# Hypernetwork products by pieces of 256 columns, their copies on ScalarE alone, and other front work between them

**Trace summary.** How to read it: one execution, slowest core, us unless ns; L and a number is a source line. 1 busy time by engine, 2 the same in 40 slices (tenths; PEclk the granted TensorE clock), 3 DMA queues, 4 the chain that set the end, 5 groups by cost and what they waited for, 6 DMA issues and landing times.

```text
span 198.9 us, 3896 instructions
## 1 busy us (share of the span) xinstructions
PE 177.7 (89%) x1321; PEld 89.9 (45%) x1321; DVE 148.8 (75%) x274; ACT 134.8 (68%) x301; POOL 56.9 (29%) x153
## 2 busy tenths in 40 slices
PE   0699889999999998989989898999999999999940
PEld 0345756545343334443433333454456755745420
DVE  2768558987668998787888989469947733499984
ACT  2030566999778676987869888767845466688890
POOL 8997100077110110111103111107300232011662
PEclk9999999999999999999999999999999999999985
DMA  4999707795996000000000000000000000000002
GB/s 140 364 393 340 226 3 225 224 238 180 301 227 145 0 7 2 1 4 3 2 5 2 4 1 3 5 3 0 3 0 2 0 0 3 0 0 0 2 3 107
DMA packets 7822, 15.76 MB, mean 79 GB/s; under 512 B 1210, under 2 KB 3194, under 8 KB 7546
## 3 DMA queue, kind: packets, MB, share of 16 engines
q1 hardware_dynamic: 7546, 15.37, 25.8%
q0 software_dynamic: 256, 0.13, 0.3%
HBM read 10.68 MB, written 4.72 MB: 77 GB/s over the span
## 4 chain that ended last, share of the span: by engine, by line
PE 66%; DVE 22%; ACT 4%; issue 3%; DMA 2%; POOL 0%; SPq 0%; DVEq 0%; ACTq 0%; POOLq 0%
PE bank L763 12%; DVE maxes L1492 11%; PE bank L733 10%; PE bank L995 7%; PE bank L843 6%; PE bank L721 6%; PE bank L544 5%; PE bank L969 3%; DVE hyper L1497 2%; DMA hyper<-in_L_cond_Wdd 2%; PE bank L744 2%; PE bank L814 2%; PE bank L645 1%; PE bank L623 1%; PE bank L556 1%
## 5 line engine op out<-in xcount | busy, mean ns | idle before, releaser
L1492 DVE TENSOR_REDUCE maxes<-bank 128x2 f32<-128x1024 f32 x64 | 77.1, 1223 | 13.4 <-PE bank L721 13.3
L1268 ACT ACTIVATE probs<-bank 128x512 f32<-128x512 f32 x128 | 68.8, 599 | 15.7 <-PE bank L733 12.6
L733 PE MATMUL bank<-Qst,Kst 64*128 64x512 f32 x128 | 43.5, 463 | 0.0
L763 PE MATMUL bank<-probs,Vst 128*32 128x256 f32 (+1 forms) x448 | 39.2, 421 | 3.0 <-DVE hyper L1497 2.9
L721 PE MATMUL bank<-Kst,Qst 64*128 64x512 f32 x128 | 39.8, 451 | 0.9 <-DVE maxes L1492 0.7
L733 PEld LDWEIGHTS bank<-Qst,Kst 64*128 64x128 f32 x128 | 18.7, 184 | 22.6 <-ACT probs L1268 14.4
L414 POOL CAST max_split<-maxes 128x8 fp32r<-128x8 f32 x16 | 3.0, 189 | 58.2 <-DVE maxes L1492 58.2
L721 PEld LDWEIGHTS bank<-Kst,Qst 64*128 64x128 f32 x128 | 15.9, 184 | 6.5 <-DVE maxes L1492 5.4
L763 PEld LDWEIGHTS bank<-probs,Vst 128*32 128x32 f32 x448 | 9.0, 107 | 20.5 <-ACT probs L1268 12.6
L422 POOL COPY Vst<-spare 128x36 f32<-128x36 f32 x32 | 6.6, 218 | 31.8 <-PE bank L763 31.8
L995 PE MATMUL bank<-up_T,hT 128*128 128x512 f32 x32 | 14.9, 599 | 0.0
(11 more groups left out here) (204 smaller groups left out, 273.8 us busy)
## 6 DMA issues: line engine op xcount, KB each, us to landing
hyper<-in_L_cond_Wdd SPq DMA_DIRECT2D x4, 512.0 KB, 5.9
hyper<-in_L_cond_Wdu SPq DMA_DIRECT2D x4, 512.0 KB, 8.2
kept_rows<-Qst SPq DMA_DIRECT2D x8, 256.0 KB, 4.0
kept_rows<-hyper SPq DMA_DIRECT2D x8, 256.0 KB, 3.2
Qst<-kept_rows SPq DMA_DIRECT2D x2, 512.0 KB, 7.8
Kst<-kept_rows SPq DMA_DIRECT2D x2, 512.0 KB, 7.9
Qst<-kept_rows SPq DMA_DIRECT2D x2, 320.0 KB, 4.3
Kst<-kept_rows SPq DMA_DIRECT2D x2, 320.0 KB, 6.0
```

Of the source, the lines that this page charges most:

```text
L733: pe.matmul(ring_bank(key), Kst[at:at + SEP, pair, c * P:(c + 1) * P], Qst[at:at + SEP, pair, :], start=True, stop=True).then_inc(S["ring_ ...
L763: mm = pe.matmul(OT_BANK[VW * j:VW * (j + 1), at:end], Vst[:, c, j, :], probs[:, c % 2, j, at:end], start=c == 0 and half != 1, stop=c == ...
L1268: act.activation(probs[:, c % 2, j, :], ring_bank(("e", g, c, j)), ACT.Exp, scale=ATTN_SCALE).then_inc(S["ring_done"], 1)
L1492: dve.tensor_reduce(maxes[:, pair % 2, :, t], S_BUF[n % 2][:, :].rearrange("p (q k) -> p q k", k=L), AX_X, ALU.max).then_inc(S["s_maxed"], 1)
```

**Old kernel.**

| what | before |
| --- | --- |
| median of three runs | 200.89 us (200.84 to 201.25) |
| the profiled execution | 200.87 us |
| its span | 198.9 us |
| TensorE busy | 177.7 us (89%) |
| VectorE busy | 148.8 us (75%) |
| ScalarE busy | 134.8 us (68%) |
| products of the hypernetwork, L544 | 9.9 us busy, 128 records |
| turns of its pieces, L1384 | 9.6 us busy, 8 of 1229 ns |
| row maxima, L1492 | 77.1 us busy, 64 of 1223 ns |

**Task.**

```python
# x (2, 512, 128), h_lang (2, 32), Wdd and Wdu (16384, 32)
dWd = ((h_lang @ Wdd.T + bdd) * 0.1).reshape(B, 128, 128)
dWu = ((h_lang @ Wdu.T + bdu) * 0.1).reshape(B, 128, 128)
down = relu(einsum('bld,bnd->bln', x, Wd + dWd) + bd)
x = x + einsum('bln,bdn->bld', down, Wu + dWu) + bu
gamma = (t @ attn_gamma_w.T)[:, None, :]
beta = (t @ attn_beta_w.T)[:, None, :]
q, k, v = (split((gamma * rmsnorm(x) + beta) @ W.T) for W in (W_q, W_k, W_v))
attn = softmax(scale * einsum('bnqd,bnkd->bnqk', q, k))
...
```

**Modification.** Each piece is multiplied in four matmuls of 256 columns, where it was eight of 128; the products of two pieces share one bank. ScalarE alone copies them: both halves of the first matrix, the first half of the second, and its third and fourth piece singly. The two matrices have a buffer each for the copied rows. The products of the first piece of the second matrix are issued ahead of the first matrix's transposes. The second matrix is loaded ahead of the four small base weights, the condition by ScalarE's queue, the bias row ahead of the second sequence. The condition's columns are made between the products; the transposes of the gate weights leave the ring for the place where those columns stood. The second sequence's bias is added earlier on VectorE. The second matrix's addition is split into two halves.

```diff
@@ -60,7 +60,7 @@
 
 
 FIRST_ORDER = [(c, j) for js in ((0, 1), (2, 3)) for c in (0, 1) for j in js] + [(c, j) for c in (2, 3) for j in range(GH)]
-OPENING = [("x", 1, 0), ("x", 1, 1), ("x", 2, 0), ("x", 2, 1), ("weights", 0), ("max", 0), ("norm",)]
+OPENING = [("x", 1, 0), ("x", 1, 1), ("x", 2, 0), ("x", 2, 1), ("max", 0), ("norm",)]
 AHEAD_OF = {(0, 1, 0): [("qk", 0)], (0, 0, 2): [("max", 1), ("qk", 1)], (0, 1, 2): [("weights", 2)], (0, 2, 2): [("max", 2)],
             (1, 0, 0): [("max", 3)], (1, 3, 0): [("max", 4)], (1, 3, 2): [("max", 5)],
             (2, 0, 0): [("weights", 3)], (2, 2, 0): [("values",)], (3, 0, 0): [("weights", 4)], (3, 2, 0): [("rows", 0)],
@@ -169,7 +169,8 @@
         max_rows = spare[0:2 * PARTS * NT, 7680:7936].rearrange("p (n l) -> p n l", n=2)
         hyperT = spare[:, :].rearrange("p (w q r) -> p w q r", w=2, r=C)
         xT = probs[:, 0, 0:2, :]
-        hyper_rows = probs[:, 0, 2:4, :]
+        hyper_rows = [probs[:, 0, 2:4, :].rearrange("p s (x q) -> p (s x) q", q=P),
+                      hyper[:, 0, 0:2 * L].rearrange("p (x q) -> p x q", q=P)]
         l0_nat = probs[:, 1, 0, :].rearrange("p (n q) -> p n q", q=P)
         qkvo = probs[:, 1, 1, :].rearrange("p (n d) -> p n d", d=D)
         l0_T = probs[:, 1, 2, 0:2 * P].rearrange("p (w q) -> p w q", q=P)
@@ -221,6 +222,9 @@
 
         block = ctx.enter_context(nc.Block())
 
+
+        def hyper_bank(w, k):
+            return (bank[k // 2], (bank[2], bank[2], bank[3], bank[5])[k])[w]
 
         def turn_over(engine, *key):
             engine.wait_ge(S["ring_done"], TURN[key] + 1)
@@ -290,8 +294,6 @@
 
         @block.sync
         def _(sp):
-            sp.dma_start(cond4[:, :, :], cond.unsqueeze(1).to_broadcast([B, 4, C])).then_inc(S["ld_cond"], 16)
-
             def hyper_piece(w, k):
                 src = (Wdd, Wdu)[w].rearrange("(p q) c -> p (q c)", q=D)
                 n = QP * C
@@ -299,15 +301,15 @@
 
             for k in range(PIECES):
                 hyper_piece(0, k)
+            for k in range(PIECES):
+                hyper_piece(1, k)
             for n, w in enumerate((Wd, bdd, Wu, bdu)):
                 src = w if n % 2 == 0 else w.rearrange("(p q) -> p q", q=D)
                 sp.dma_start(l0_nat[:, n, :], src).then_inc(S["ld_l0"], 16)
-            for k in range(PIECES):
-                hyper_piece(1, k)
             sp.dma_start(x_tok[:, 0], x_d[0]).then_inc(S["ld_x0"], 16)
             sp.dma_start(bd_col[:, :], bd.rearrange("(p a) -> p a", a=1)).then_inc(S["ld_bd"], 16)
+            sp.dma_start(row_in[:, 0, :], bu.rearrange("(a d) -> a d", a=1).to_broadcast([P, D])).then_inc(S["ld_bu"], 16)
             sp.dma_start(x_tok[:, 1], x_d[1]).then_inc(S["ld_x1"], 16)
-            sp.dma_start(row_in[:, 0, :], bu.rearrange("(a d) -> a d", a=1).to_broadcast([P, D])).then_inc(S["ld_bu"], 16)
             for n, w in enumerate((Wq, Wk, Wv, Wo)):
                 sp.dma_start(qkvo[:, n, :], w).then_inc(S["ld_qkvo"], 16)
             sp.dma_start(out_nat[:, :], out_w).then_inc(S["ld_out"], 16)
@@ -316,7 +318,7 @@
                 sp.dma_start(row_in[:, n + 1, :], v.rearrange("(a d) -> a d", a=1).to_broadcast([P, D])
                              ).then_inc(S["ld_rows"], 16)
 
-            sp.wait_ge(S["hyper_mm"], 2)
+            sp.wait_ge(S["hyper_mm"], 2 * PIECES)
             for n, w in enumerate((gate_w, hidden_w)):
                 sp.dma_start(gate_hidden[:, n], w.rearrange("(p m) d -> p m d", m=M)).then_inc(S["ld_gh"], 16)
             for s in range(2):
@@ -537,25 +539,22 @@
             def hyper_product(w, k):
                 pe.wait_ge(S["hyper_turned"], PIECES * w + k + 1)
                 pe.wait_ge(S["block_ready"], PB)
-                turned = hyperT[:, w, QP * k:QP * (k + 1), :].rearrange("p q (h i j) -> p h j i q", h=2, j=4)
-                for h in range(2):
-                    rows_out = bank[2 * w + h].rearrange("p (i q) -> p i q", q=D)
-                    for j in range(4):
-                        last = pe.matmul(rows_out[C * j:C * (j + 1), :, QP * k:QP * (k + 1)], cond_block[:, :],
-                                         turned[:, h, j], start=True, stop=True, tile_position=(0, C * j),
-                                         skip_group_check=True)
-                if k == PIECES - 1:
-                    last.then_inc(S["hyper_mm"], 1)
-
-
-            def hyper_transpose(w):
-                pe.wait_ge(S["hyper_outA"], w + 1)
-                pe.wait_ge(S["hyper_outD"], w + 1)
-                for h in range(2):
+                turned = hyperT[:, w, QP * k:QP * (k + 1), :].rearrange("p q (x j) -> p j x q", j=4)
+                rows_out = hyper_bank(w, k).rearrange("p (x q) -> p x q", q=2 * QP)
+                for j in range(4):
+                    last = pe.matmul(rows_out[C * j:C * (j + 1), :, QP * (k % 2):QP * (k % 2 + 1)], cond_block[:, :],
+                                     turned[:, j], start=True, stop=True, tile_position=(0, C * j), skip_group_check=True)
+                last.then_inc(S["hyper_mm"], 1)
+
+
+            def hyper_transpose(w, hs=range(2)):
+                for h in hs:
+                    if h == 0 or w == 0:
+                        pe.wait_ge(S["hyper_out"], (2, 5)[w])
                     for i in range(4):
-                        last = pe.transpose(bank[2 * w + h][:, i * P:(i + 1) * P], hyper_rows[:, h, i * P:(i + 1) * P],
+                        last = pe.transpose(bank[2 * w + h][:, i * P:(i + 1) * P], hyper_rows[w][:, 4 * h + i, :],
                                             ident[:, :])
-                last.then_inc(S["hyper_tr"], 1)
+                    last.then_inc(S["hyper_tr"], 1)
 
             def transpose_l0():
                 pe.wait_ge(S["ld_l0"], 16 * 4)
@@ -573,8 +572,10 @@
                               ).then_inc(S["down_mm"], 1)
 
             def l0_up(b, half):
-                pe.wait_ge(S["wb_ready"], 2 * B)
+                pe.wait_ge(S["wb_ready"], 3 * B)
                 pe.wait_ge(S["down_relu"], 2 * b + half + 1)
+                if b == 1 and half == 1:
+                    pe.wait_ge(S["first_weight_out"], 1)
                 for t in (2 * half, 2 * half + 1):
                     last = pe.matmul(l0_bank(b, t)[:, t * D:(t + 1) * D], downT[:, b, t * P:(t + 1) * P], wbT[:, 1, b, :],
                                      start=True, stop=True)
@@ -587,15 +588,25 @@
                     last = pe.transpose(bank[6][:, n * P:(n + 1) * P], qkvo[:, n, :], ident[:, :])
                 last.then_inc(S["qkvo_tr"], 1)
 
+            def first_weight():
+                pe.wait_ge(S["ld_gh"], 32)
+                pe.wait_ge(S["cols_ready"], 1)
+                for m in range(M):
+                    last = pe.transpose(bank[7][:, m * P:(m + 1) * P], gate_hidden[:, 0, m, :], ident[:, :])
+                last.then_inc(S["first_weight_tr"], 1)
+
             hyper_product(0, 0)
             hyper_product(0, 1)
             transpose_small(0)
             hyper_product(0, 2)
             hyper_product(0, 3)
+            condition_columns(0)
+            hyper_product(1, 0)
+            hyper_transpose(0)
+            hyper_product(1, 1)
+            hyper_product(1, 2)
             transpose_l0()
-            hyper_transpose(0)
-            for k in range(PIECES):
-                hyper_product(1, k)
+            hyper_product(1, 3)
             transpose_x(0)
             hyper_transpose(1)
             pe.wait_ge(S["l0_sum"], 1)
@@ -604,7 +615,7 @@
             l0_up(0, 1)
             transpose_x(1)
             transpose_qkvo()
-            condition_columns(0)
+            first_weight()
             l0_down(1)
 
             def feed_forward_weights(f):
@@ -879,7 +890,6 @@
             scores_for_max(4)
             value_products(0, (0, 1))
             scores_for_max(5)
-            beside_scores(("weights", 0))
             beside_scores(("max", 0))
             scores_for_max(6)
             beside_scores(("norm",))
@@ -1065,11 +1075,16 @@
 
         @block.scalar
         def _(act):
-            def hyper_out(w):
-                act.wait_ge(S["hyper_mm"], w + 1)
-                if w:
-                    act.wait_ge(S["hyper_tr"], w)
-                act.activation(hyper_rows[:, 0, :], bank[2 * w], ACT.Copy).then_inc(S["hyper_outA"], 1)
+            def hyper_out(w, ks):
+                act.wait_ge(S["hyper_mm"], PIECES * w + ks[-1] + 1)
+                at, end = QP * (ks[0] % 2), QP * (ks[-1] % 2 + 1)
+                src = hyper_bank(w, ks[0]).rearrange("p (x q) -> p x q", q=2 * QP)[:, :, at:end]
+                half = 2 * QP * (ks[0] // 2)
+                act.activation(hyper_rows[w][:, :, half + at:half + end], src, ACT.Copy).then_inc(S["hyper_out"], 1)
+
+            def first_weight_out():
+                act.wait_ge(S["first_weight_tr"], 1)
+                act.activation(gate_hiddenT[:, 0, :], bank[7], ACT.Copy).then_inc(S["first_weight_out"], 1)
 
             def x_out(b):
```

(57 more changed lines are left out.)

**Effect.** Run time stayed within half a per cent, down by 0.44%.

| what | before | after |
| --- | --- | --- |
| median | 200.96 us (5 runs, 200.84 to 201.25) | 200.16 us (5 runs, 199.91 to 200.40) |
| ratio | | 0.9956, interval 0.9942 to 0.9971 |
| span of the profiled execution | 198.9 us | 198.4 us |
| products of the hypernetwork | 9.9 us busy, 128 records | 9.6 us busy, 64 records |

The change makes the kernel 0.8 us faster by the medians and 0.44% (0.9 us) by the ratio, where 3.4 us were forecast.

A forecast was written before the change was run, and what follows sets the result against it. Loading and turning the two hypernetwork matrices were taken to bound the kernel up to 20 us, a nearly full TensorE from 33 us. Gains 2.9 + 0.4 + 0.6 = 3.9 us, less 0.5: 200.89 - 3.4 = 197.5 us, range 196.2 to 199.4.

The forecast's parts named there:

- the loads would set the pace: Front, second hypernetwork matrix: with no copy between the turns, last piece turned near 16.1 us and multiplied by 17.1 us.
- the forecast 2.9 us: Front: transposes that ended at 21.56 us were to end near 18.6 us, 2.9 us earlier.
- The 0.4 us of the condition columns: Ahead of second down product: columns (0.98 us) leave, gate weights' transposes (about 0.6 us) replace them; 0.4 us won before normalised tokens' transposes.
- The 0.6 us of the gate weights: In the chain at 38.58 us: the gate weights' transposes, 0.59 us, leave TensorE's full stretch, winning 0.6 us.
- The 0.5 us taken off: Allowance against the 3.9 us sum: gate weights may land late, and VectorE's maxima pace part of the chain.
- The named way to a slower end: Ring's banks shift one place; 64 row maxima cost 0.07 us more each, losing 4.5 us: 201.5 us; slower by over 0.2%: 0.03.
- the turns would end early: Front, VectorE's turns of the second matrix: last piece turned near 16.1 us, where the old turns ended at 18.25 us.
- the first scores' stretch stays full: From 33 us TensorE is nearly full: 38.01 of 40.00 us between 60 and 100 us.
- about as much as comes off TensorE ahead of it reaches the end: Before 33 us: a microsecond taken off the path, or off TensorE's work behind it, should reach the end.

**Why the prediction was wrong, and where it was right.**

- **Main cause: TensorE's own work sets the time of the front, before the change as after it.** The prediction said that with VectorE's copy gone the loads would set the pace, with the last piece turned near 16.1 us and multiplied by 17.1 us. The turn was near enough (16.64 us). The product ended at 20.31 us. The step that failed is the one from "the piece is turned" to "the piece is multiplied": it gave TensorE one piece's time and never added up its own queue. In the 12.15 us from the transposes of the conditioning weights to the down product TensorE had been idle for only 0.63 us, so no earlier turn or copy could win 2.9 us there. In the changed kernel it works without a gap over this stretch, and its items sum to 12.04 us. With the condition columns (0.98 us of TensorE) left out and nothing else moved, the first scores started 1.07 us earlier and the kernel took 199.14 instead of 200.16 us (0.6 us less by the ratios).
- **Gaps that were not empty.** The two waits for the copies, 0.86 us each, had already held the transposes of the base weights and of the tokens. Removing the waits put these (0.59 us each) and the condition columns in line. Of the forecast 2.9 us nothing arrived: the down product started at 21.89 instead of 21.56 us, 0.33 us later. A part of this is not TensorE's work: its first products started 0.44 us earlier than before, but it then stood idle for 0.95 us until the conditioning weights had landed, a wait that the prediction does not have.
- **The 0.4 us of the condition columns: 0.2 us behind, 0.98 us in front.** The prediction let the columns leave the chain and gave them no cost in their new place. Putting them earlier cost the same 0.98 us in the full part of the front. In their old place they made room: from the first down product to the first scores the changed kernel is 0.23 us faster. It is not more because VectorE's normalised tokens became the later release; their transposes ended at 27.31 instead of 27.20 us. With the columns moved back alone the kernel took 200.03 us, no resolvable difference.
- **The 0.6 us of the gate weights: mis-sized, 0.29 us in the traces.** Their 0.59 us left the full stretch, but the next item, the transposes of the first maxima, then waited until GpSimd had split VectorE's maxima (38.77 us) and a ScalarE copy was done (38.81 us). With the gate weights put back alone the kernel took 200.39 us, 0.23 us more than the changed one, and the interval of its ratio (up to 0.9973) leaves no room for 0.6 us.
- **The 0.5 us taken off** had two reasons. Late gate weights were none: the loads had landed by 24.45 us, and their transposes started at 24.91 us. That VectorE's maxima pace a part of the chain was right, and is the 0.3 us that the gate weights did not bring. The allowance was far too small for what was missing.
- **The named way to a slower end did not come.** The row maxima were to fall out of step and cost 0.07 us more each; they took 1222 ns each against 1223 before. (Its 201.5 us reckons with the whole 3.9 us of gain; with the forecast 3.4 us it would be 202.0.)
- **Where the measured 0.8 us come from.** Of the 0.58 us between the two traces at the last scaling, 0.42 us arise in VectorE's last 3 us, in lines that the change does not touch, and are an accident of how many instructions stand ahead of them: one idle wait more on VectorE gave 2.69 instead of 2.28 us for that stretch and raised the ratio to the kernel before from 0.9956 to 0.9979; in the kernel before, the same wait took the stretch from 2.70 to 2.28 us. The other 0.16 us are won ahead of it, the gate weights' 0.29 us less 0.10 us lost at the first scores, and a few hundredths lost along the way. The four matmuls of 256 columns add nothing: with eight of 128 in the changed kernel it took 200.15 us. The remaining 0.2 us between traces and medians lie within the spread of the runs.
- **Right:** that the turns would end early (1.6 us earlier, where 2.1 were forecast), that the first scores' stretch stays full (38.01 of 40.00 us), and that about as much as comes off TensorE ahead of it reaches the end. The direction came out too, but about half of the gain is luck.
- **Still open:** whether the new order of the loads pays. With the condition and the small base weights back in their old order the kernel took 200.50 us, 0.3 us more, within the intervals. The last of the conditioning weights, which hold TensorE up where they land behind its first products, landed between 8.9 and 10.4 us over the profiled executions (in the kernel before at 8.90 us, and with one idle wait more on VectorE at 9.97 us), and this moves the first scores by some tenths of a microsecond. How much cheaper products would bring is open too: with the products in bfloat16 the kernel took 199.22 us where 197.0 were expected, as TensorE's other records ran at almost twice their length there. What holds VectorE back for the 0.42 us was not identified either.

**What to carry to other kernels.**

Before a wait is taken out of one engine, add up what the engine that was waiting has in its own queue, with what already runs inside the wait: a gap that is filled with work moved from later gives back nothing if the whole queue is then the chain. Work moved earlier is only free in idle time that stays idle. And a gain of a few tenths of a microsecond should be looked for where the change is before it is credited to it; an idle instruction more on the same engine is a cheap test.

**What the runs showed of the hardware.**

- VectorE's last stretch took 2.70 and 2.69 us in the two kernels whose traces hold 335 VectorE records, 2.28 or 2.29 us in the six with 334, and 2.28 us in the one with 336. The Trainium skill, page "Runtime: NRT & Kernel Launch", section "Instruction fetch mechanics", says that engines refill their instructions in blocks, at a cost that is mostly hidden. No row here shows that this gap is a refill.
- A piece of the products (1,024 float32 columns) took about 1.2 us both as four matmuls of 256 columns and as eight of 128 (1.21 us in the chain at the least, either way).
- With the products in bfloat16 (one record where float32 leaves two), TensorE's other records ran at almost twice their length (1.79 against 0.98 us for the condition columns) until about 19 us, while the profile's granted clock read 1.00. It had been idle for 2.0 us between 6.4 and 10.1 us, against 0.95 us with float32. That the lower level stretched the records is inferred from one trace.
- The first four transposes of the conditioning weights took 0.61 to 1.04 us in the chain from one profiled execution to the next.
- The last of the four conditioning weights that the front needs (16 KB each) landed at 8.90 to 10.36 us from one profiled execution to the next.
